# A feature-crossing tower over eight tiles of 128 rows: tiles that start their pass over w7 one by one, half a pass apart, instead of in groups of two

## The edit

A tile is no longer half of a group. Tile `t` begins its own pass over the 71 units 35 or 36 units after tile `t-1` did, so two tiles are in work at any unit but the first 35 and the last 36, which have one tile; there are 319 units, each with its own load of `w7`. When two tiles are in work they are in different parts of `h`, yet at the same unit of `w7`, modulo 71: tile `t+1` starts at `w7`'s unit 35 and wraps around. Only tile 0 is pooled before the first unit. Tile 1's first 24 fields are gathered into the place of the label slabs, and eight slab places are used once the embeddings are done with. Each tile has its own turn through `out8`, its labels and the small network. VectorE's items are placed among the units by a plan that is computed when the kernel is built, from assumed durations; SyncE's loads have the plan's order. Loops on the engines are written out.

```diff
-GT = 2
-GROUPS = TILES // GT
-PHASE_UNITS = [COARSE, COARSE, 1, COARSE // 3]
-PHASE_AT = [0, COARSE, 2 * COARSE, 2 * COARSE + 1]
+PARTS = [(0, COARSE, 0), (3, 5, 0), (1, COARSE, 0), (2, 1, 0), (3, 5, 5)]
+PART_AT = [0, 30, 35, 65, 66]
+STAGGER = PART_AT[2]
+STARTS = [UNITS * (t // 2) + STAGGER * (t % 2) for t in range(TILES)]
+ENDS = [at + UNITS for at in STARTS]
+TOTAL = ENDS[-1]
...
-QUOTA = [0, 21, 21, 33, SLABS]
...
+def active(u):
+    return sorted((t for t in range(TILES) if STARTS[t] <= u < ENDS[t]), key=lambda t: t % 2)
...
+COST = {"dots": 39, "wsums": 46, "slab": 32, "mask": 15, "normalise": 10, "pooled": 10}
+CROSS, UNIT, GATHER, LOAD_W7, LOAD_SLAB = (0, 7, 14), (0, 28, 55), 145, 20, 33
...
+def plan():
+    before, items, tail = [], [[] for _ in range(TOTAL)], []
+    pool = [item for t in range(1, TILES) for item in pool_items(t)]
+    slabs = [("slab", t, s) for t in range(TILES) for s in range(SLABS)]
...
+            due = FIRST_CROSS if c < 2 else begun[c - 2] + 0.45 * UNIT[len(active(c - 2))]
+            held = npool < len(pool) and c > STARTS[pool[npool][1]] - 8
...
+        wanted = max(0, (u - UNITS - 4) * 172 // (TOTAL - UNITS - 7))
+        urgent = False
+        if item:
+            left = sum(COST[kind] for kind, t, _ in pool[npool:] if t == item[1])
+            urgent = held or left > (STARTS[item[1]] - 9 - u) * (UNIT[2] - CROSS[2]) * 0.8
+        if item and at <= now and (urgent or nslab >= wanted or slab_at > now):
+            pass
+        elif slab and slab_at <= now and (nslab < wanted + 4 or c == TOTAL):
+            item = slab
...
+            for kind, n in LOADS:
+                if kind == "w7":
+                    if n >= RING:
+                        sp.wait_ge(unit_used, n - RING + 1)
+                    sp.dma_start(w7_sb[:, n % RING, :], w7[n % UNITS]).then_inc(w7_loaded[n % RING], 16)
+                    continue
+                slot, _ = slab_slot(n)
...
+                sp.dma_start(slab_place(slot).rearrange("p k e -> p (k e)"),
+                             label_rows[t, :, s * SLAB * EMB:(s + 1) * SLAB * EMB]
+                             ).then_inc(slab_loaded[slot], 16)
...
+            take(BEFORE)
+            for u in range(TOTAL):
+                cross(u)
+                take(ITEMS[u])
+            take(TAIL)
...
+            for u in range(TOTAL):
+                rows, tiles = rows_of(u), active(u)
+                pe.wait_ge(w7_loaded[u % RING], 16 * (u // RING + 1))
+                for m in range(FINE):
+                    pe.wait_ge(chunk_ready, u * FINE + m + 1)
+                    for t in tiles:
+                        last = pe.matmul(acc[:, t % 3, 0:EMB],
+                                         prod[0:rows, u % RING, m, t % 2 * P:(t % 2 + 1) * P],
+                                         w7_sb[0:rows, u % RING, m * EMB:(m + 1) * EMB],
+                                         start=u == STARTS[t] and m == 0,
+                                         stop=u == ENDS[t] - 1 and m == FINE - 1)
+                    if m == FINE - 1:
+                        last.then_inc(unit_used, 1)
+                    if m == 0 and u + 2 < TOTAL:
+                        turn_coarse(u + 2)
```

More of the change, by code:

```diff
@@ L57 @@
 SLOTS = 3
+X_SLOTS = FIELDS // SLAB
+END_SLOTS = X_SLOTS + SLOTS
+OUT8 = 3
 DIAGS = 5
-assert FIELDS % DIAGS == 0
-END_SLOTS = 5
 JUNK = 4
+LAB_FIELDS = SLOTS * SLAB
 QC, QCN = 120, 2 * EMB // 120
 EC, ECN = 100, EMB // 100
-ZC, ZCN = 100, LABELS // 100
+ZW = LABELS + CTX
+ZC, ZCN = ZW // 2, 2
 M1, M2 = TOP1 // P, TOP2 // P
-DOTS = 2 * FG
-HALF = FG
-QUOTA = [0, 21, 21, 33, SLABS]
[L73 to L100, removed]
@@ L149 @@
[L149 to L166, removed]
+CONSTS = 16
@@ new lines, with part_of, part_count, rows_of @@
+FILLS = (FINE + 1) // 2
+CHAIN = 8
+HEAD_ABS = FG
+def active(u):
+    return sorted((t for t in range(TILES) if STARTS[t] <= u < ENDS[t]), key=lambda t: t % 2)
+def part_of(u):
+    return sum(u % UNITS >= at for at in PART_AT) - 1
+def part_count(u):
+    return u // UNITS * len(PARTS) + part_of(u)
+def phase_of(u):
+    phase, _, first = PARTS[part_of(u)]
+    return phase, u % UNITS - PART_AT[part_of(u)] + first
+def rows_of(u):
+    return PHASE_ROWS[phase_of(u)[0]]
+def begins_part(u):
+    return u % UNITS in PART_AT
@@ new lines, in schedule @@
+def schedule():
+    at = {}
+    for u in range(1, TOTAL):
+        if begins_part(u):
+            first = u - (9 if phase_of(u)[0] == 2 else 5)
+            for n in range(FILLS):
+                at[(first + n) * FINE + 2] = ("fill", u, n)
+    for t in range(TILES):
+        if t:
+            at[(STARTS[t] - 7) * FINE + 2] = ("qt", t, 0)
+            at[(STARTS[t] - 6) * FINE + 2] = ("h", t, 0)
+        if ENDS[t] < TOTAL:
+            at[ENDS[t] * FINE + 4] = ("f7t", t, 0)
+            at[ENDS[t] * FINE + 8] = ("out8", t, 0)
+    late = []
+    tops = ("zt", "h1", "h2", "y")
+    for t in range(TILES):
+        tick = (LABELLED.get(t, TOTAL) + 1) * FINE + 2
+        taken = sorted(at)
+        while any(tick - 4 < k < tick + 19 for k in taken):
+            tick += 1
+        if tick + 16 > TOTAL * FINE:
+            late.append(t)
+            continue
+        for n, name in enumerate(tops):
+            at[tick + 4 * n] = (name, t, 0)
+    end = [("f7t", TILES - 1, 0), ("out8", TILES - 1, 0)] + [(name, t, 0) for t in late for name in tops]
+    copies = {}
+    for tick, (name, of, n) in sorted(at.items()):
+        if name == "f7t":
+            copies.setdefault(tick - 2, []).append(("f7s", of, 0))
+        if name == "fill" and phase_of(of)[0] >= 2:
+            copies.setdefault(tick - 2, []).append(("dup", of, n))
+        copies.setdefault(tick + (2 if name == "fill" else 3), []).append((name, of, n))
+    return at, end, copies
@@ L410, in _, with gather @@
-            pool.memset(tick, 0.0).then_inc(pool_ticks, 1)
-            tile(0, first=True)
-            tile(1, second=True)
-            with pool.Fori(2, TILES) as t:
-                tile(t)
+            pool.dma_start(ids_sb[:], ids.rearrange("(t p) n -> p t n", p=P)).then_inc(ids_loaded, 16)
+            pool.wait_ge(ids_loaded, 16)
+            def gather(t, n):
+                pool.indirect_dma_start(
+                    out=row_of(t, n), out_offset=None, in_=tables[n],
+                    in_offset=bass.IndirectOffsetOnAxis(ap=ids_sb[:, t, n:n + 1], axis=0)
+                ).then_inc(gathered[t % 2][n // FG], 16)
@@ new lines, in _ @@
+            for n in range(FIELDS):
+                gather(0, n)
+            pool.wait_ge(copied, ECN + 2)
+            for n in range(LAB_FIELDS):
+                gather(1, n)
+            for n in range(LAB_FIELDS, FIELDS):
+                if n == LAB_FIELDS or n % FG == 0:
+                    used = (n // FG + 1) * FG
+                    pool.wait_ge(wsum_done, used)
+                    pool.wait_ge(diag_used, used)
+                gather(1, n)
+            pool.wait_ge(wsum_done, FIELDS)
@@ new lines, in _ @@
+            pool.wait_ge(diag_used, FIELDS)
+            for t in range(2, TILES):
+                for n in range(FIELDS):
+                    if t > 2 and n % FG == 0 or t == 2 and n >= LAB_FIELDS and (n == LAB_FIELDS or n % FG == 0):
+                        pool.wait_ge(wsum_done, wsums_before(t - 1) + 2 * FG * (n // FG + 1))
+                    gather(t, n)
+            for t in (TILES - 2, TILES - 1):
+                for j in range(NFG):
+                    pool.wait_ge(gathered[t % 2][j], gathers(t))
@@ new lines, in slab, with take @@
+            def slab(t, s):
+                if s == 0:
+                    dve.wait_ge(out8_ready, t + 1)
+                slot, loads = slab_slot(t * SLABS + s)
+                dve.wait_ge(slab_loaded[slot], 16 * loads)
+                for k in range(SLAB):
+                    row(ROWS_BEFORE["slab", t, s] + k, slab_place(slot)[:, k, :], out8[:, t % OUT8, :],
+                        z[:, t, s * SLAB + k:s * SLAB + k + 1])
+            def take(items):
+                for kind, t, n in items:
+                    if kind == "dots":
+                        dots(t, n)
+                    elif kind == "mask":
+                        mask(t)
+                    elif kind == "normalise":
+                        normalise(t)
+                    elif kind == "wsums":
+                        wsums(t, n)
+                    elif kind == "pooled":
+                        pooled(t)
+                    elif kind == "slab":
+                        slab(t, n)
@@ L636, in _ @@
+            for half in range(HALVES):
+                dots(0, half)
+            mask(0)
+            normalise(0)
+            wsums_even()
+            pooled_with()
+            take(BEFORE)
[3 more added lines that the diff above has]
+            take(TAIL)
         @block.tensor
@@ L642, in done, with after_copies @@
                 steps.pe += 1
-            def after_copies(n):
-                steps.act += n
```

(170 more changed lines are left out.)

946 lines of the change are left out of this document (383 added, 563 removed).

## The computation

```python
mask = jnp.sign(jnp.sum(jnp.abs(x), axis=2))[..., None]
q1 = _attn_pool(x, mask, w1, b1, w2)      # softmax of exp((x @ w1 + b1) @ w2) over the 50 fields
q2 = _attn_pool(x, mask, w3, b3, w4)
h = jnp.concatenate([q1, q2], axis=1) @ w5 + b5
f6 = h @ w6 + b6
iu, ju = jnp.triu_indices(E, k=1)
g = (v @ v.T)[iu, ju]
cross = h[:, iu] * h[:, ju] * g
f7 = cross @ w7 + b7
out8 = jnp.concatenate([f6, f7], axis=1) @ w8 + b8
z = jnp.einsum('bu,bku->bk', out8, label_embedding)
...
h = jnp.concatenate([z, dense_ctx], axis=1)
h = jnp.maximum(h @ W_top1 + b_top1, 0.0)
h = jnp.maximum(h @ W_top2 + b_top2, 0.0)
y = h @ W_top3
```

## The kernel as it stood

| | |
|---|---|
| median of 3 runs | 2075.9 us (2073.81 to 2078.22) |
| profiled execution, span | 2077.7 us |
| TensorE matmul busy | 1743.7 us (84%) |
| VectorE busy | 1684.6 us (81%) |
| ScalarE busy | 975.8 us (47%) |
| GpSimd busy | 492.0 us (24%) |
| DMA | 531.53 MB, mean 256 GB/s |

### Profiler output for the unedited kernel

One profiled execution on the slowest core, in us unless ns is written; L12 is line 12 of the kernel. 1 busy time (PEld: TensorE's weight loads), 2 busy tenths in 40 slices (PEclk: granted clock), 3 DMA queues, 4 the chain that ended last, 5 costly groups with the idle time before them and its releaser, 6 DMA issues.

```text
span 2077.7 us, 33908 instructions
## 1 busy us (share of the span) xinstructions
PE 1743.7 (84%) x7132; PEld 1284.1 (62%) x7132; DVE 1684.6 (81%) x5874; ACT 975.8 (47%) x2810; POOL 492.0 (24%) x456
## 2 busy tenths in 40 slices
PE   2414899999999999899999989999999999997004
PEld 1203577777777776677677766776777777775002
DVE  4957577686838999899979998999668888776894
ACT  1635574566546644565366445653444444531000
POOL 6572724800850066005500570000000000000000
PEclk9657899999999999999999999999999999999555
DMA  7141555744665779488948796767679999997992
GB/s 233 46 116 34 158 187 190 246 155 139 220 201 201 291 288 380 173 312 288 368 165 320 282 360 244 285 223 296 254 286 356 376 356 369 349 359 290 360 363 112
DMA packets 91112, 531.53 MB, mean 256 GB/s; under 512 B 14987, under 2 KB 15257, under 8 KB 65353
## 3 DMA queue, kind: packets, MB, share of 16 engines
q1 hardware_dynamic: 71489, 468.29, 60.7%
q0 software_dynamic: 19456, 61.67, 9.8%
q10 hardware_dynamic: 8, 0.00, 0.0%
HBM read 529.90 MB, written 0.00 MB: 255 GB/s over the span
## 4 chain that ended last, share of the span: by engine, by line
PE 50%; issue 21%; DVE 18%; POOL 5%; DVEq 3%; DMA 2%; ACT 1%; ACTq 0%; POOLq 0%
PE acc L694 42%; DVE junk L438 12%; POOL x L402 5%; DVE qa L487 3%; DVE prod L535 3%; PE coarse L663 2%; DVEq L437 2%; PE acc L846 1%; PE acc L735 1%; DMA lab<-in_labels 1%; POOL columns L384 1%; PE acc L754 1%; DVEq L438 1%; PE acc L795 1%; PE acc L756 1%
## 5 line engine op out<-in xcount | busy, mean ns | idle before, releaser
L694 PE MATMUL acc<-w_sb,prod 128*128 128x300 f32 (+1 forms) x5680 | 1513.5, 420 | 42.2 <-ACT prod L911 40.2
L694 PEld LDWEIGHTS acc<-w_sb,prod 128*128 128x128 f32 (+1 forms) x5680 | 1058.7, 192 | 373.2 <-ACT prod L911 38.7
L911 ACT ACTIVATE prod<-prod,g_all 128x256 f32<-128x256 f32 x1420 | 622.0, 494 | 10.6 <-DVE prod L535 10.5
L535 DVE TENSOR_TENSOR prod<-fine,coarse (+2 forms) x284 | 420.9, 1484 | 208.2 <-PE coarse L663 180.7
L438 DVE SCALAR_TENSOR_TENSOR junk<-lab,out 128x300 f32<-128x300 f32 x1200 | 483.4, 469 | 44.7 <-DMA lab<-in_labels 33.4
L402 POOL DMA_INDIRECT x<-in_tbl,ids_sb x400 | 460.7, 1152 | 120.0 <-issue 117.3
L935 ACT ACTIVATE picked<-hh 128x256 f32 (+4 forms) x284 | 117.2, 413 | 534.8 <-DVE prod L535 533.4
L438 DVE SCALAR_TENSOR_TENSOR junk<-x,score_u 128x300 f32<-128x300 f32 x800 | 322.3, 473 | 33.3 <-DMA x<-in_tbl,ids_sb 28.8
L487 DVE SCALAR_TENSOR_TENSOR qa<-x,ex,qa 128x300 f32<-128x300 f32 x668 | 300.1, 523 | 0.0
L438 DVE SCALAR_TENSOR_TENSOR junk<-x,out 128x300 f32<-128x300 f32 x400 | 156.9, 466 | 30.9 <-ACT out L1035 22.9
L384 POOL TENSOR_TENSOR columns<-columns 128x1 f32<-128x1 f32 x43 | 26.1, 608 | 597.9 <-DVE qa L487 538.7
(11 more groups left out here) (84 smaller groups left out, 553.8 us busy)
## 6 DMA issues: line engine op xcount, KB each, us to landing
w_sb<-in_w SPq DMA_DIRECT2D x284, 750.0 KB, 4.6
lab<-in_labels SPq DMA_DIRECT2D x150, 1200.0 KB, 7.6
x<-in_labels SPq DMA_DIRECT2D x50, 1200.0 KB, 8.5
x<-in_tbl,ids_sb POOLq DMA_INDIRECT x400, 4.2
prod<-in_v_i SPq DMA_DIRECT2D x1, 710.0 KB
prod<-in_v_j SPq DMA_DIRECT2D x1, 710.0 KB
w_sb<-in_w SPq DMA_DIRECT2D x1, 703.1 KB
top_sb<-in_top SPq DMA_DIRECT2D x1, 512.0 KB
```

The source lines that it names most:

```text
L535: dve.tensor_tensor(out.rearrange("p o m b -> p (o m) b"), fines.rearrange("p o m b -> p (o m) b"), window, ALU.mult).then_inc(cross_ready, 1)
L694: last = pe.matmul(acc[g % 2][:, t, 0:EMB], prod[0:rows, slot, m, t * P:(t + 1) * P], w7_sb[0:rows, slot, m * EMB:(m + 1) * EMB], start=fi ...
L911: act.activation(prod[:, slot, m, :], prod[:, slot, m, :], ACT.Copy, scale=g_all[:, bass.ds(u * FINE + m, 1)]).then_inc(chunk_ready, 1)
```

## Measured

Change in run time: -6.3%.

The changed kernel takes 1943.88 us (median of four runs, 1943.5 to 1944.88) beside 2077.06 for the kernel before; the ratio is 0.9367, 95% interval [0.935, 0.9384], a gain of 133 us. The profiled execution spans 1942.3 us.

A forecast was written before the change was run, and what follows sets the result against it. The prediction took the ends as bound by VectorE and loads, the middle by TensorE with VectorE close behind. It summed 130 + 112 + 1457 + 200 + 17 = 1916 us, range 1865 to 1985.

The forecast's parts named there:

- the start: Before the first unit: some 99 us of tile 1's pooling moves under one-tile units; first w7 matmul near 130 us.
- the first 35 units: One-tile units at the start, where VectorE also pools tile 1: 3.2 us a unit, 112 us.
- the end: From unit 284: loads of 77 MB, 198 to 223 us, VectorE 156 + 26; taken as 200, plus 17 last network.
- the middle: 249 two-tile units holding almost all pooling and six tiles' labels: 5.85 us a unit, 1457 us.
- The slower side: One-tile units take as long as two-tile ones and full VectorE slips middle to 6.1 us: about 2,090 us, chance 0.06.

## Review

### Why the prediction was right, and which of its terms were off

The prediction was a gain, 1916 us in a range of 1865 to 1985; the kernel took 1943.9. The direction and the mechanism held; the terms of the sum were off by 1 us at the start, 18 in the first 35 units and 48 at the end, all too few, and by 41 too many in the middle. That the whole is only 28 us off is in part luck, since the middle made up for most of the end.

**The main cause.** Work that stood alone at both ends of the kernel now runs under the w7 matmuls, and the placing of VectorE's rows lets TensorE go on while it does: the last w7 matmul starts 60 us earlier (1814.4 us against 1874.2), and what follows it is 76 us shorter. Of the 133 us, pooling tile 1 before the first unit again took back 50 (62 at the start itself); spreading VectorE's rows evenly from tile 2 on, in place of the plan, took back 52; with both undone the kernel took 2049.1 us, still 29 under the one before. That rest is an end 77 us shorter and a start 24 us earlier, less a pass that is 68 us longer with its 35 extra units. So 81 us of the gain stand without the plan, and the plan adds the other 52. Neither is enough to explain the gain alone. Nor is the 81 the stagger's alone: the earlier start in it came with tile 1 pooled before the first unit, and so from something else in the change.

**The start: right in its time, in part by luck.** The prediction took 99 us off for tile 1's pooling and put the first w7 matmul at 130 us; it came at 131.4 (233.4 before). But with tile 1 pooled before the first unit again it came at 210.8. So the pooling that moved is 79 of the 102 us, for 40 of tile 1's 100 dot products still stand before the first unit; the other 23 are an opening that is shorter even with tile 1 pooled in it. Its gathers begin 32 us earlier there, at 72.1 us in place of 104.5, and VectorE waits 14.6 us for gathers in place of 28.8. The prediction had no term for that, and no run shows it alone. For tile 1's pooling beside one-tile units the prediction allowed 3.2 us for each of these 35 units, 112 in all; they took 130, or 3.7 each. With tile 1 pooled before them they took 113, or 3.2 each, so the missing 0.5 us of a unit is the pooling beside it.

**The middle: predicted 1457 us, measured 1415.** The prediction took 5.85 us a two-tile unit, with VectorE at 91%, beside the 95% of the kernel before, where TensorE was idle for 22 and 18 us in the two full stages. (Its 91% is the share of the first 35 units and the middle together, 1569 us in its own terms; of the 1457 us that it gave the middle the same work would be 98%.) VectorE was at 92% in the middle, and TensorE was idle for 9 us in all, at 5.69 us a unit. A busy share did not settle this: with the same rows spread evenly, VectorE busy for the same 1298 us, the stretch was 1462 us. What counts is whether the next product is due when VectorE is in the middle of a group of rows. With the same amounts spread evenly the w7 matmuls waited 32 us there for scaled products, and in one such wait the trace has VectorE going from label row to label row without a pause before it takes the product; with the plan they waited 0.2 us.

The Trainium skill, "Perfetto Trace Analysis", section "Identifying the Most-Contended Engine", warns that TensorE's matmul busy share says little of how near it is to its peak. This trace agrees: TensorE reads 99% busy through the middle of the changed kernel (1406.69 of 1415.50 us), and 97% through the evenly spread one (1422.51 of 1462.30), so that 16 us of the 47 us difference stand in the busy column. The granted clock of that stretch was 0.99 in place of 1.00: 51 matmul records took over 0.55 us there, where their usual length is 0.42, and 6 in the changed kernel.

**The end: predicted 217 us from the start of unit 284, measured about 265.** This is the term that was most off. The prediction took the larger of two totals, bytes to load and rows for VectorE, as if both ran throughout. (Its 77 MB are 78.5 at the 1024 bytes of the page's KB, 201 to 227 us in place of 198 to 223, which changes little.) They ran one after the other. In the last 35 units loads held the pace: w7 for one tile costs the same 750 KB as for two, DMA was 93% busy, a unit took 3.9 us with TensorE waiting 21.5 us in all for w7, and VectorE was busy for 89 of 138 us. Behind them VectorE had some 115 us of rows left while the DMA share fell to 0.72. Leaving out the last 34 loads of w7 brought the units to 3.07 us and the kernel to 1919.85 us: 24 us is what the second reading of that half of w7 costs.

The Trainium skill, "DMA: Bandwidth & Descriptors", section "Where 436 GB/s comes from", gives about 358 GB/s as what binds transfers between HBM and SBUF, and works it out as one core's half of a stack's 716 GB/s. This kernel runs on one core, and it reached 388 GB/s over 125 us of loads (the last units of the run with tile 1 pooled before the first unit, DMA share 0.98), above that half; the measurement decides.

**The end again: what made it shorter than before.** After the last w7 matmul the kernel took 127.9 us instead of 203.5. VectorE had stood 22.9 us for the last group's `out8`, 12 of them behind that matmul, and then went through 400 rows in 165 us; now tile 6's rows fill the wait, and 115 us of rows are left. The last network, one tile's in place of two tiles', takes 13 us instead of 27.

**The slower side** that the prediction named, one-tile units that take as long as two-tile ones and a middle at 6.1 us a unit, did not come: one-tile units took 3.7 to 3.9 us, and two-tile units 5.69.

**Open.** The plan was not tried on groups of two, so what it would be worth there isn't shown. The trace of the kernel before bounds one part: its w7 matmuls waited 40.2 us for scaled products in all. Nor is it shown which part of the change makes the opening 23 us shorter.

### What to carry to other kernels

When the ends of a kernel are held by one engine and its middle by another, start the independent tiles one by one rather than in groups, and price both ends separately: here pooling one tile under the units gave 50 us, and the end paid 24 us for a second reading of half the weights. Look at an end as a chain of stretches, each with its own limit, and add them; the larger of two totals is only a lower bound. On an engine that takes its work in order, and feeds another with a short ring between them, place the long work against the moments at which its products are due: the same rows, spread evenly, cost 47 us.

### What the runs showed of the hardware

A step half as wide took half the time on TensorE, where nothing stood between the steps. The chain of the kernel before has two-tile units that wait for nothing, two of which follow each other here (start, us, engine, line, instructions); below them two one-tile units of the run without the last loads of w7, from its timeline:

```profile
242.34 5.05 PE acc L694 x20
247.61 5.05 PE acc L694 x20
```

```profile
1709.24 2.69 PE L821 MATMUL acc<-w_sb,prod 128*128 128x300 f32 x10
...
1711.88 2.69 PE L821 MATMUL acc<-w_sb,prod 128*128 128x300 f32 x10
```

The two-tile units stand 5.27 us apart and the one-tile units 2.64, both at a granted clock of 1.00. The mean of 3.07 us a unit in that run is more than this because other matmuls stand between the units: 35 units of 2.64 us are 92 of the 107 us, and the other 15 are tile 6's `out8`, two tiles' small networks and what prepares the windows. A mean over a stretch is not the price of a step.

The second reading of half of w7 was 27 MB. Beside it the last units moved 364 GB/s at a DMA share of 0.93; with half as many matmuls to a load, a load that the two-tile units hide is hidden no more.
